# Expert routing: the rank and the marks of the experts not chosen move from VectorE to GpSimd

## Chip, core and metric

The kernel runs on one core of a Trainium2 chip. The metric is the time of one execution on the device in microseconds; what is quoted is the median of the runs shown. Moments of the trace are microseconds from the start of the profiled span.

## What is computed

Eight sequences of 512 tokens with 128 features pass six blocks in turn, each with a layer norm and a residual: a dense mixture of eight experts (F), an RWKV attention (R), F again, a top-1 mixture of experts (E), a causal attention (M), and E again. The change lies in the two E blocks:

```python
def _L1_ffn_ref(x, router_w, router_b, expert_w, expert_b):
    logits = jnp.einsum('bsd,ed->bse', x, router_w) + router_b
    probs = jax.nn.softmax(logits, axis=-1)
    weights = jnp.max(probs, axis=-1)
    top1 = jnp.argmax(probs, axis=-1)
    y_all = jnp.einsum('bsd,eod->bseo', x, expert_w) + expert_b
    y = jnp.take_along_axis(y_all, top1[:, :, None, None], axis=2)[:, :, 0, :]
    return y * weights[:, :, None]
...
x = x + 0.5 * _L1_ffn_ref(_layernorm(x, axis=-1), ...)
```

So for each token the expert with the largest logit is taken (the first one on a tie), and its output is scaled with its probability.

## The kernel before

Each engine has its own program, written out by hand; semaphores tie them together, and each engine runs its instructions in the order in which they stand. One sequence of 512 tokens is a batch b (0 to 7), and has four tiles k of 128 tokens. In an E block the work on a batch goes like this.

TensorE (`moe` under `block.tensor`) multiplies a tile with all eight experts into a pair of PSUM banks (`products`; three pairs rotate, and a tile's pair is free when the tile three before it has been picked), makes the logits of the next batch (`logits`), transposes the marks of the experts not chosen (`others`, line 2168), and adds to each tile's products the expert bias and a large negative number for each expert not chosen (`bias_and_others`, line 2158). VectorE then picks the chosen expert with a maximum over the eight experts (`pick_expert`, line 1655). ScalarE scales it with the probability (`weigh`, line 983), and GpSimd adds it to the residual (`add`, line 699).

VectorE's loop over batches holds, after the four picks of a batch: behind tile 0 the norm's statistics of batch b + 3 (`prep_bn`, line 1325) and `route` for batch b + 1 (the largest logit, line 1626, and the logits shifted by it, line 1628); behind tile 1 `select` for batch b + 1; behind tile 2 `statistics` (mean and variance, line 1331, the negated mean, line 1335, the variance plus epsilon, line 1336); behind tile 3 `invert_sum` (lines 1644 and 1647).

`select` is three instructions: the rank (line 1633: where the shifted logit is at least 0, the constant 8 - e, else 0; 32 columns), its maximum over the experts (line 1635), and the marks (line 1640: rank not equal to maximum, written in four copies, 128 columns). TensorE's `others` waits for the marks.

GpSimd's loop over batches holds `add(b - 1)`, `x_lower(b + 2)` (line 616: the low half of a normed batch, after ScalarE's `x_upper` has made the high half; SyncE then turns both by DMA), `prep_rstd(b + 3)` (line 612, a power) and `norm(b + 3)` (line 693, four instructions that use the negated mean and the reciprocal deviation).

In the first E block the loop on VectorE runs over all eight batches. In the second it runs from batch 1, as the first batch's routing and picks are woven into the end of the attention.

Of the kernel before, what the change touches and what calls it, by code (L numbers as in the profile page):

```python
# [9 lines left out]
ALU = mybir.AluOpType  # L10
# [13 lines left out]
W_UP = 2.0 ** 6  # L24
W_DOWN = 1.0 / W_UP

E_OUT = 2.0 ** 14
E_PUSH = 2.0 ** 16 - 2.0 ** 12
E_GROUP = 32
M_UP = 2.0 ** 12  # L30
# [48 lines left out]
def build(nc, x, ffn_router, ffn_w, lin, col, bias, con, half, big, out):  # L79
    with ExitStack() as ctx:  # L80
# [3 lines left out]
        def sem(name):  # L84
            return ctx.enter_context(nc.semaphore(name))
# [214 lines left out]
        def over(t, n, c):  # L300
# [29 lines left out]
            "e_logits_in_psum", "e_logits_shifted", "e_exp", "e_sum_inverse", "e_prob_ready", "e_not_chosen",  # L330
            "e_not_chosen_transposed", "e_not_chosen_rows")]
        s_erows_in, s_erows, s_ebias = sem("e_rows_loaded"), sem("e_rows_set"), sem("e_bias_rows_placed")
        s_estep = sem("e_routing_step")
        E_STEPS = 4

        def expert_banks(t):

# [271 lines left out]
        def _(pool):  # L609
# [74 lines left out]
            def moe(ph):  # L684
                n0, use = ph["n0"], ph["use"]
                t0 = use * NS

                def norm(bx):
                    n = n0 + SUB * bx
                    pool.wait_ge(s_rstd, n + SUB)  # L690
                    pool.wait_ge(s_xlo, n)
                    for q in range(SUB):
                        ins = pool.tensor_scalar(x_norm[:, q * P:(q + 1) * P], sub(x_tok, SUB * (bx % NB) + q), ln_neg[:, q:q + 1],
                                                 ln_rstd[:, q:q + 1], ALU.add, ALU.mult)
                    ins.then_inc(s_xn, SUB)

                def add(b):
                    pool.wait_ge(s_ez, t0 + SUB * (b + 1) + SUB)
                    pool.tensor_tensor(seq(x_tok, b), seq(x_tok, b), e_z[b % 2], ALU.add).then_inc(s_eadd, SUB)

                if use == 0:
                    begin(pool, ph["i"])
                    pool.memset(q_parts[:, 3 * S:4 * S], 0.0).then_inc(s_mset, 1)
                    pool.memset(k_parts[:, 3 * S:4 * S], M_UP).then_inc(s_mset, 1)
                    for v in v_aug:
                        pool.memset(v, 0.0).then_inc(s_mset, 1)
                    pool.wait_ge(s_mset, 4)
                    for v in v_aug:
                        pool.memset(by(v, SUB * H)[:, :, K:2 * K], 1.0).then_inc(s_mset, 1)

                last = NB + 2 if ph["next"] else NB
                if use:
                    prep_rstd(n0 + LEAD)
                    norm(2)
                    x_lower(n0 + LEAD)
                for b in range(NB):
                    if b:
                        add(b - 1)
                        if b + 2 < last:
                            x_lower(n0 + SUB * (b + 2))  # L720
                    if b + 3 < last:
                        prep_rstd(n0 + SUB * (b + 3))
                        norm(b + 3)
                if use == 0:
                    add(NB - 1)
# [596 lines left out]
        def _(dve):  # L1322
# [292 lines left out]
            def moe(ph, start, rest):  # L1615
                n0, use = ph["n0"], ph["use"]
                t0, b0 = use * NS, use * NB

                def step(b, k):

                    dve.wait_ge(s_estep, b * E_STEPS + k)

                def route(b):

                    dve.wait_ge(s_elg, b + 1)
                    dve.tensor_reduce(e_max, by(bank(7, 0, SUB * E), SUB), AX_X, ALU.max).then_inc(s_estep, 1)
                    step(b, 1)
                    dve.tensor_tensor(by(e_shift, SUB), by(bank(7, 0, SUB * E), SUB), over(e_max, SUB, E), ALU.subtract).then_inc(s_esh, 1)

                def select(b):  # L1630

                    dve.wait_ge(s_esh, b + 1)
                    dve.scalar_tensor_tensor(e_rank, e_shift, 0.0, con_("rev_index"), ALU.is_ge, ALU.mult).then_inc(s_estep, 1)  # L1633
                    step(b, 2)
                    dve.tensor_reduce(e_first, by(e_rank, SUB), AX_X, ALU.max).then_inc(s_estep, 1)
                    step(b, 3)
                    dve.wait_ge(s_eoutp, b)
                    rank = e_rank.rearrange("p (q o e) -> p q o e", q=SUB, o=1).to_broadcast([P, SUB, P // E_GROUP, E])
                    first = e_first.rearrange("p (q o c) -> p q o c", q=SUB, o=1).to_broadcast([P, SUB, P // E_GROUP, E])
                    dve.tensor_tensor(e_not.rearrange("p (q o c) -> p q o c", q=SUB, c=E_GROUP)[:, :, :, 0:E], rank, first, ALU.not_equal).then_inc(s_enot, 1)  # L1640

                def invert_sum(b):
                    dve.wait_ge(s_eexp, b + 1)
                    dve.tensor_reduce(e_sum, by(e_exp, SUB), AX_X, ALU.add).then_inc(s_estep, 1)
                    step(b, 4)
                    dve.wait_ge(s_eprob, b)
                    dve.reciprocal(e_rec, e_sum).then_inc(s_erec, 1)

                def pick_expert(t, k):

                    dve.wait_ge(s_ey, t + 1)
                    dve.wait_ge(s_ez, t + 1)
                    at = 2 * expert_banks(t)
                    experts = psum[:, at * BANK:(at + 2) * BANK]
                    dve.tensor_reduce(e_pick[:, k * P:(k + 1) * P], experts.rearrange("p (e c) -> p c e", e=E), AX_X, ALU.max).then_inc(s_epick, 1)  # L1655

                def add_picked(b, k):
                    dve.wait_ge(s_epick, t0 + SUB * b + k + 3)
                    dve.wait_ge(s_eprob, b0 + b + 1)
                    x_sub = sub(x_tok, SUB * b + k)  # L1660
                    dve.scalar_tensor_tensor(x_sub, e_pick[:, k * P:(k + 1) * P], e_prob[b % 2][:, k:k + 1], x_sub, ALU.mult, ALU.add).then_inc(s_elast, 1)

                def statistics(bx):
                    dve.wait_ge(s_xn, n0 + SUB * bx)
                    prep_aggr(n0 + SUB * bx, True)

                if use == 0 and start:
                    dve.wait_ge(s_erows, 3)
                    route(b0)
                    select(b0)  # L1670
                    invert_sum(b0)
                if use and start:
                    b, what = start
                    if what == "route":
                        route(b0 + b)
                    if what == "select":
                        select(b0 + b)
                    if what == "invert":
                        invert_sum(b0 + b)
                    if what == "spread":  # L1680
                        prep_bn(n0 + SUB * b, SUB * b)
                    if what == "statistics":
                        statistics(b)
                    if what in range(SUB):
                        pick_expert(t0 + SUB * b + what, what)
                if not rest:
                    return
                if use == 0:
                    begin(dve, ph["i"])

                last = NB + 2 if ph["next"] else NB
                for b in range(use, NB):
                    more = b < NB - 1
                    for k in range(SUB):
                        if not (use and b == 1 and k == 0):
                            pick_expert(t0 + b * SUB + k, k)
                        if use and not more:
                            add_picked(b, k)
                        if k == 0 and b + 3 < last:
                            if b + 3 >= NB:  # L1700
                                dve.wait_ge(s_eadd, t0 + SUB * (b + 4 - NB) + LEAD)
                            if use:
                                dve.wait_ge(s_mout, b + 4)
                            prep_bn(n0 + SUB * (b + 3), SUB * ((b + 3) % NB))
                        if k == 0 and more:
                            route(b0 + b + 1)
                        if k == 1 and more:
                            select(b0 + b + 1)
                        if k == 0 and not more and ph["next"] == ("M",):
                            attention(plan[ph["i"] + 1], 1, False)  # L1710
                        if k == 2 and b + 3 < last:
                            statistics(b + 3)
                        if k == 3 and more:
                            invert_sum(b0 + b + 1)
# [1159 lines left out]
```

## Time and profile before

| | us |
|---|---|
| median of three runs | 1586.47 |
| lowest, highest | 1585.89, 1592.25 |
| the profiled execution | 1587.52 |
| its span, from the first to the last instruction | 1585.8 |

Over the whole span TensorE is busy 96%, VectorE 80%, ScalarE 59% and GpSimd 59%; the granted TensorE clock is 0.993 of full speed. Those shares are averages over six blocks. The first E block lies at about 1186 to 1251 us of the span, the second at about 1519 to 1586. A window cut from one pick of tile 0 to the next is one batch of such a block; the windows give the busy time of each engine in it (PE, the matmuls of TensorE; PEld, its weight loads; DVE, VectorE; ACT, ScalarE; POOL, GpSimd; behind each the count of instructions), and the timelines the order of its instructions.

### The profile page before, as it was taken

What the parts mean: (1) busy time and instruction counts of PE and PEld (TensorE: products, weight loads), DVE (VectorE), ACT (ScalarE), POOL (GpSimd) and SP (SyncE); (2) the same over time, 40 slices, a digit from 0 to 9 for tenths busy, and PEclk for the clock granted to TensorE, in tenths of its full rate; (3) what the DMA queues carried; (4) which work ended last, traced back from release to release, by engine and by line L of the source; (5) the groups of instructions that cost most, each with busy time, mean ns of one, the idle gap of its engine ahead of it and who ended that gap; (6) DMA issues with size and microseconds to landing.
All of it is one profiled execution on the core that took longest, in us unless ns stands there. A gap on an engine that the chain in (4) does not pass through costs nothing. (4 is left out here: it accounts for less than half of the span.)

```text
span 1585.8 us, 43554 instructions
## 1 busy us (share of the span) xinstructions
PE 1527.1 (96%) x15760; PEld 910.0 (57%) x15760; DVE 1264.2 (80%) x2662; ACT 934.4 (59%) x1826; POOL 934.7 (59%) x806
## 2 busy tenths in 40 slices
PE   7999999999999899799999999999998899999998
PEld 4666666666666666566666666666663334444443
DVE  7976777777877788786776777768779889999968
ACT  6755555555655433365555555556553378888843
POOL 2865756657664299875756657657446334444454
PEclk9999999999999999999999999999999899999999
DMA  4300000000001243200000000000001212111112
GB/s 163 104 11 5 7 0 7 7 0 7 5 5 34 46 83 76 42 5 5 8 1 7 7 0 7 3 4 8 2 15 28 47 36 61 36 42 46 26 35 67
DMA packets 74636, 43.40 MB, mean 27 GB/s; under 512 B 54106, under 2 KB 71162, under 8 KB 74372
## 3 DMA queue, kind: packets, MB, share of 16 engines
q1 hardware_dynamic: 74500, 41.60, 10.9%
q8 instruction: 84, 1.38, 0.4%
q14 instruction: 52, 0.43, 0.1%
HBM read 10.47 MB, written 2.10 MB: 8 GB/s over the span
## 5 line engine op out<-in xcount | busy, mean ns | idle before, releaser
L642 POOL TENSOR_TENSOR scratch<-scratch 128x512 f16<-128x512 f32 x379 | 440.9, 1164 | 375.4 <-ACT scratch L850 375.0
L845 ACT ACTIVATE scratch<-psum 128x512 f32<-128x512 f32 x512 | 305.2, 597 | 398.0 <-PE psum L2008 397.1
L1420 DVE SCALAR_TENSOR_TENSOR scratch<-psum,scratch 128x512 f32<-128x512 f32 x512 | 352.4, 689 | 234.8 <-PE psum L2008 212.4
L2050 PE MATMUL psum<-ffn_down_hi,scratch 128*128 128x128 f16 x2048 | 369.3, 219 | 0.3
L2051 PE MATMUL psum<-ffn_down_lo,scratch 128*128 128x128 f16 x2048 | 369.4, 219 | 0.0
L2052 PE MATMUL psum<-ffn_down_hi,scratch 128*128 128x128 f16 x2048 | 369.4, 219 | 0.0
L850 ACT ACTIVATE scratch<-scratch 128x512 f16<-128x512 f32 x512 | 318.6, 622 | 9.0 <-DVE scratch L1420 8.9
L2050 PEld LDWEIGHTS psum<-ffn_down_hi,scratch 128*128 128x128 f16 x2048 | 200.3, 98 | 58.9 <-DVE scratch L1427 0.5
L2051 PEld LDWEIGHTS psum<-ffn_down_lo,scratch 128*128 128x128 f16 x2048 | 200.4, 98 | 58.1
L2052 PEld LDWEIGHTS psum<-ffn_down_hi,scratch 128*128 128x128 f16 x2048 | 200.4, 98 | 0.0
L2006 PE MATMUL psum<-x_hi,ffn_gate_hi 128*128 (+1 forms) x512 | 194.5, 380 | 1.5 <-ACT scratch L845 1.5
L2006 PE MATMUL psum<-x_hi,ffn_up_hi 128*128 (+1 forms) x512 | 194.1, 379 | 1.9 <-DVE scratch L1420 1.9
L2007 PE MATMUL psum<-x_lo,ffn_gate_hi 128*128 (+1 forms) x512 | 194.6, 380 | 0.0
L2008 PE MATMUL psum<-x_hi,ffn_gate_lo 128*128 (+1 forms) x512 | 194.4, 380 | 0.0
L2008 PE MATMUL psum<-x_hi,ffn_up_lo 128*128 (+1 forms) x512 | 194.0, 379 | 0.0
L2007 PE MATMUL psum<-x_lo,ffn_up_hi 128*128 (+1 forms) x512 | 194.0, 379 | 0.0
L635 POOL TENSOR_TENSOR scratch<-e_const,scratch 128x16 f32<-128x16 f32 x56 | 169.5, 3027 | 0.0
L1435 DVE SCALAR_TENSOR_TENSOR x_tok<-psum,scratch,x_tok 128x128 f32 (+1 forms) x512 | 143.0, 341 | 3.5 <-DVE scratch L1410 3.3
L1867 DVE TENSOR_REDUCE scratch<-psum 128x2 f32<-128x768 f32 (+1 forms) x192 | 120.6, 682 | 6.2 <-PE psum L2490 6.1
L1180 ACT ACTIVATE scratch<-psum 128x384 f32<-128x384 f32 x256 | 112.8, 493 | 20.1 <-PE psum L2477 19.9
L776 POOL TENSOR_SCALAR_AFFINE_SELECT scratch<-scratch 128x512 f32<-128x512 f32 x96 | 59.4, 634 | 77.5 <-ACT scratch L1180 77.4
L612 POOL TENSOR_TENSOR ln_rstd<-ln_var,neg_half 128x4 f32<-128x4 f32 x48 | 48.5, 1011 | 79.1 <-DVE ln_var L1336 77.7
(230 smaller groups left out, 2663.7 us busy)
## 6 DMA issues: line engine op xcount, KB each, us to landing
scratch<-scratch SPq DMA_DIRECT2D x96, 128.0 KB, 2.7
raw<-in_ffn_w_dram SPq DMA_DIRECT2D x8, 768.0 KB, 4.3
ffn_up_hi<-scratch SPq DMA_DIRECT2D x32, 128.0 KB, 2.8
x_tok<-in_x_dram SPq DMA_DIRECT2D x8, 256.0 KB, 6.8
out_dram<-x_tok SPq DMA_DIRECT2D x7, 256.0 KB, 2.3
raw<-in_lin_dram SPq DMA_DIRECT2D x1, 1092.0 KB
x_hi<-scratch SPq DMA_TRANSPOSE x46, 2.3
x_lo<-scratch SPq DMA_TRANSPOSE x46, 2.3
```

Of the source, the lines that this page charges most:

```text
L635: pool.tensor_tensor(lg_exp[:, c], e_const[:], lg_shift[:, c], ALU.pow).then_inc(s_exp, 1)
L642: pool.tensor_tensor(h_lo[r], h32[r], h_hi[r], ALU.subtract).then_inc(s_plo, 1)
L845: act.activation(gate_act[k % 2], bank(k % 2), ACT.Silu, scale=W_DOWN).then_inc(s_s, 1)
L850: act.activation(h_hi[k % HSLOTS], h32[k % HSLOTS], ACT.Copy).then_inc(s_hhi, 1)
L1420: dve.scalar_tensor_tensor(h32[k % HSLOTS], bank(5 + k % 2), W_DOWN, gate_act[k % 2], ALU.mult, ALU.mult).then_inc(s_h, 1)
L1435: ins = dve.scalar_tensor_tensor(x_sub, bank(2 + e % 2, n * P, (n + 1) * P), cw[:, n * E + e:n * E + e + 1], x_sub, ALU.mult, ALU.add)
L2006: pe.matmul(dst, lhs[0], rhs[0], start=first, stop=False)
L2007: pe.matmul(dst, lhs[0], rhs[1], start=False, stop=False)
L2008: return pe.matmul(dst, lhs[1], rhs[0], start=False, stop=last)
L2050: pe.matmul(dst, h_hi[r][:, cols], hi, start=k % FC == 0 and n == 0, stop=False, skip_group_check=True)
L2051: pe.matmul(dst, h_hi[r][:, cols], lo, start=False, stop=False, skip_group_check=True)
L2052: ins = pe.matmul(dst, h_lo[r][:, cols], hi, start=False, stop=k % FC == FC - 1 and n == SUB - 1, skip_group_check=True)
```

## The change

For batches 2 to 7 of each E block the rank and the marks are made by GpSimd, the rank in two instructions (the comparison, then the product with the constant), and VectorE keeps the maximum alone. For batches 0 and 1 `select` stays on VectorE. The marks are now the maximum minus the rank (0 for the chosen expert, 1 to 8 for the others), and `E_OUT` is 2^12 in place of 2^14. In GpSimd's loop the order becomes `rank(b + 1)`, `x_lower(b + 2)`, `not_chosen(b + 1)`, `add(b - 1)`, `prep_rstd(b + 3)`, `norm(b + 3)`; before, it was `add`, `x_lower`, `prep_rstd`, `norm`. New semaphores tie rank, maximum and marks together.

```diff
-E_OUT = 2.0 ** 14
+E_OUT = 2.0 ** 12
...
+        s_etop, s_erank, s_efirst = sem("e_at_top"), sem("e_ranked"), sem("e_first_found")
...
-        E_STEPS = 4
+        E_STEPS = 2
+
+        def mark_others(engine):
+            rank = e_rank.rearrange("p (q o e) -> p q o e", q=SUB, o=1).to_broadcast([P, SUB, P // E_GROUP, E])
+            first = e_first.rearrange("p (q o c) -> p q o c", q=SUB, o=1).to_broadcast([P, SUB, P // E_GROUP, E])
+            return engine.tensor_tensor(e_not.rearrange("p (q o c) -> p q o c", q=SUB, c=E_GROUP)[:, :, :, 0:E], first, rank, ALU.subtract)
...
+                def rank(b):
+                    pool.wait_ge(s_esh, b + 1)
+                    pool.wait_ge(s_efirst, b)
+                    pool.tensor_scalar(e_rank, e_shift, 0.0, None, ALU.is_ge).then_inc(s_etop, 1)
+                    pool.wait_ge(s_etop, b // NB * (NB - 2) + b % NB - 1)
+                    pool.tensor_tensor(e_rank, e_rank, con_("rev_index"), ALU.mult).then_inc(s_erank, 1)
+
+                def not_chosen(b):
+                    pool.wait_ge(s_efirst, b + 1)
+                    pool.wait_ge(s_eoutp, b)
+                    mark_others(pool).then_inc(s_enot, 1)
...
                 for b in range(NB):
+                    if b and b + 1 < NB:
+                        rank(use * NB + b + 1)
+                    if b and b + 2 < last:
+                        x_lower(n0 + SUB * (b + 2))
+                    if b and b + 1 < NB:
+                        not_chosen(use * NB + b + 1)
                     if b:
                         add(b - 1)
-                        if b + 2 < last:
-                            x_lower(n0 + SUB * (b + 2))
                     if b + 3 < last:
                         prep_rstd(n0 + SUB * (b + 3))
                         norm(b + 3)
...
+                def first_of(b):
+
+                    dve.wait_ge(s_erank, b + 1)
+                    dve.wait_ge(s_enot, b)
+                    dve.tensor_reduce(e_first, by(e_rank, SUB), AX_X, ALU.max).then_inc(s_efirst, 1)
+
                 def select(b):
 
                     dve.wait_ge(s_esh, b + 1)
-                    dve.scalar_tensor_tensor(e_rank, e_shift, 0.0, con_("rev_index"), ALU.is_ge, ALU.mult).then_inc(s_estep, 1)
-                    step(b, 2)
-                    dve.tensor_reduce(e_first, by(e_rank, SUB), AX_X, ALU.max).then_inc(s_estep, 1)
-                    step(b, 3)
+                    dve.scalar_tensor_tensor(e_rank, e_shift, 0.0, con_("rev_index"), ALU.is_ge, ALU.mult).then_inc(s_erank, 1)
+                    first_of(b)
+                    dve.wait_ge(s_efirst, b + 1)
                     dve.wait_ge(s_eoutp, b)
...
+                    mark_others(dve).then_inc(s_enot, 1)
...
-                        if k == 1 and more:
-                            select(b0 + b + 1)
+                        if k == 1 and more and b == 0:
+                            select(b0 + 1)
+                        if k == 1 and more and b:
+                            first_of(b0 + b + 1)
```

## Rows read from the trace of the kernel before

**Rows 1.** The page's first line.
```profile
span 1585.8 us, 43554 instructions
```

**Rows 2.** Windows of single batches: stretch, length, busy us of each engine, clock, DMA, GB/s.
```profile
1203.25:1210.88 7.63, 6.83 (x50) 2.93 (x49) 7.42 (x22) 2.83 (x9) 5.09 (x8) 1.00 0.16 37
...
1233.78:1243.09 9.31, 6.83 (x50) 2.93 (x49) 7.52 (x23) 3.16 (x10) 6.77 (x12) 1.00 0.13 28
...
1250.66:1257.93 7.27, 5.78 (x51) 2.77 (x52) 6.11 (x10) 0.40 (x1) 1.26 (x1) 0.71 0.41 93
...
1563.12:1570.73 7.61, 6.87 (x50) 2.85 (x49) 6.54 (x13) 3.15 (x10) 4.17 (x7) 1.00 0.24 69
1570.73:1577.65 6.92, 6.83 (x50) 2.93 (x50) 5.85 (x12) 2.43 (x7) 1.26 (x2) 1.00 0.10 38
```

**Rows 3.** The chain that ended last, in order of time: start us, us, what.
```profile
1207.76 1.23 DVE scratch L1655
```

**Rows 4.** Timeline of VectorE, one middle batch: start us, us, instruction, operands, count.
```profile
1205.49 0.19 DVE L1628 TENSOR_TENSOR scratch<-psum,scratch 128x32 f32<-128x32 f32 x1
1205.60 1.21 DVE L1655 TENSOR_REDUCE scratch<-psum 128x128 f32<-128x1024 f32 x1
1206.73 0.56 DVE L1633 SCALAR_TENSOR_TENSOR scratch<-scratch,con_sb 128x32 f32<-128x32 f32 x1
1207.33 0.19 DVE L1635 TENSOR_REDUCE scratch<-scratch 128x4 f32<-128x32 f32 x1
1207.55 0.29 DVE L1640 TENSOR_TENSOR raw<-scratch 128x128 f16<-128x128 f32 x1
1207.76 1.22 DVE L1655 TENSOR_REDUCE scratch<-psum 128x128 f32<-128x1024 f32 x1
...
1209.30 0.17 DVE L1335 TENSOR_SCALAR ln_neg<-ln_mv 128x4 f32<-128x4 f32 x1
1209.37 0.16 DVE L1336 TENSOR_SCALAR ln_var<-ln_mv 128x4 f32<-128x4 f32 x1
1209.44 1.22 DVE L1655 TENSOR_REDUCE scratch<-psum 128x128 f32<-128x1024 f32 x1
```

**Rows 5.** Timeline of GpSimd, the same batch; idle time before, with its releaser, in brackets.
```profile
1204.86 1.27 POOL L699 TENSOR_TENSOR x_tok<-x_tok,scratch 128x512 f32<-128x512 f32 x1
1206.10 1.15 POOL L616 TENSOR_TENSOR scratch<-x_norm,scratch 128x512 f16<-128x512 f32 x1
1209.68 1.02 POOL L612 TENSOR_TENSOR ln_rstd<-ln_var,neg_half 128x4 f32<-128x4 f32 x1 [2.44 <-DVE ln_var L1336]
1210.80 1.73 POOL L693 TENSOR_SCALAR x_norm<-x_tok,ln_neg,ln_rstd 128x128 f32<-128x128 f32 x4
```

**Rows 6.** Timeline of TensorE, the same batch.
```profile
1208.18 0.39 PE L2168 MATMUL psum<-half_sb,raw 128*128 128x128 f16 x4
1209.03 0.39 PE L2006 MATMUL psum<-scratch,x_hi 128*128 128x512 f16 x1 [0.47 <-DVE scratch L1655]
...
1210.43 0.39 PE L2158 MATMUL psum<-raw,scratch 32*128 32x512 f16 x4
```

**Rows 7.** Groups by line, GpSimd: a memset of 16 columns; busy us, mean ns.
```profile
L619 POOL MEMSET e_const<- 128x16 f32 x1 | 0.1, 111 | 0.0
```

**Rows 8.** Timelines of VectorE and of GpSimd, 484 to 486 us.
```profile
485.06 0.49 DVE L1336 TENSOR_SCALAR ln_var<-ln_mv 128x4 f32<-128x4 f32 x1
...
484.37 1.16 POOL L642 TENSOR_TENSOR scratch<-scratch 128x512 f16<-128x512 f32 x1 [2.49 <-ACT scratch L850]
```

**Rows 9.** Timeline of TensorE's weight loads, batch 7 of the second stage.
```profile
1575.13 0.42 PEld L2168 LDWEIGHTS psum<-half_sb,raw 128*128 128x128 f16 x4
```

**Rows 10.** Timeline of TensorE, end of the first expert stage.
```profile
1241.25 0.39 PE L2006 MATMUL psum<-scratch,x_hi 128*128 128x512 f16 x1 [2.15 <-DVE scratch L1655]
```

**Rows 11.** Timelines of GpSimd and TensorE, batch 1 of the second stage.
```profile
1534.08 1.73 POOL L693 TENSOR_SCALAR x_norm<-x_tok,ln_neg,ln_rstd 128x128 f32<-128x128 f32 x4
...
1537.25 0.40 PE L2168 MATMUL psum<-half_sb,raw 128*128 128x128 f16 x4
```

More of the change, by code:

```diff
@@ L1628, in route @@
                     dve.tensor_tensor(by(e_shift, SUB), by(bank(7, 0, SUB * E), SUB), over(e_max, SUB, E), ALU.subtract).then_inc(s_esh, 1)
+                def first_of(b):
+                    dve.wait_ge(s_erank, b + 1)
+                    dve.wait_ge(s_enot, b)
+                    dve.tensor_reduce(e_first, by(e_rank, SUB), AX_X, ALU.max).then_inc(s_efirst, 1)
                 def select(b):
                     dve.wait_ge(s_esh, b + 1)
-                    dve.scalar_tensor_tensor(e_rank, e_shift, 0.0, con_("rev_index"), ALU.is_ge, ALU.mult).then_inc(s_estep, 1)
-                    step(b, 2)
-                    dve.tensor_reduce(e_first, by(e_rank, SUB), AX_X, ALU.max).then_inc(s_estep, 1)
-                    step(b, 3)
+                    dve.scalar_tensor_tensor(e_rank, e_shift, 0.0, con_("rev_index"), ALU.is_ge, ALU.mult).then_inc(s_erank, 1)
+                    first_of(b)
+                    dve.wait_ge(s_efirst, b + 1)
                     dve.wait_ge(s_eoutp, b)
-                    rank = e_rank.rearrange("p (q o e) -> p q o e", q=SUB, o=1).to_broadcast([P, SUB, P // E_GROUP, E])
-                    first = e_first.rearrange("p (q o c) -> p q o c", q=SUB, o=1).to_broadcast([P, SUB, P // E_GROUP, E])
-                    dve.tensor_tensor(e_not.rearrange("p (q o c) -> p q o c", q=SUB, c=E_GROUP)[:, :, :, 0:E], rank, first, ALU.not_equal).then_inc(s_enot, 1)
+                    mark_others(dve).then_inc(s_enot, 1)
                 def invert_sum(b):
@@ L1644, in invert_sum @@
                     dve.tensor_reduce(e_sum, by(e_exp, SUB), AX_X, ALU.add).then_inc(s_estep, 1)
-                    step(b, 4)
+                    step(b, 2)
                     dve.wait_ge(s_eprob, b)
```

## Prediction

> **What bounds the kernel now.** I read the page first: the span is 1585.8 us [rows 1], inside a profiled execution of 1587.52 us. The sum below is made against that span; the median of the three runs, 1586.47, is 1.05 us under the profiled execution, and I take the saving off the median unchanged. Then the windows, cut at the pick of tile 0 of successive batches in the two expert stages: in a middle batch of 7.63 us VectorE is busy 7.42, TensorE 6.83 and GpSimd 5.09 [rows 2]. The chain of waits runs through VectorE's picks there [rows 3]. The timeline of VectorE for that batch has no idle time on any line [rows 4], that of GpSimd waits 2.44 us for VectorE's variance [rows 5], and that of TensorE waits 0.47 us for a pick [rows 6]. So the order on VectorE sets the length of a middle batch, and TensorE is close behind.
>
> I write moments as an offset from the pick of tile 0, the start of the stretch at 1203.25. Before [rows 4]: shift 2.24 to 2.43, pick of tile 1 at 2.35, rank at 3.48, maximum at 4.08, marks next, pick of tile 2 at 4.51, negated mean at 6.05, variance at 6.12, pick of tile 3 at 6.19, next batch at 7.63. The rank takes 0.56 us and ends at 1207.29, 0.04 after GpSimd's subtraction for x_lower, which runs from 1206.10 for 1.15 us [rows 4, 5]: VectorE's instruction with two SBUF inputs stood still behind GpSimd's.
>
> **VectorE: three instructions become one.** The maximum now starts where the rank did, at 3.48, if the rank is ready. From such a small instruction to the next pick takes 0.11 us (shift to pick of tile 1 [rows 4]), so tile 2 is picked at 3.59 in place of 4.51: 0.92 us a batch are taken away, the stall included. With nothing else the rest follows: negated mean 5.13, pick of tile 3 at 5.27, next batch at 6.71.
>
> **GpSimd: three instructions more, in another order.** Its batch was add 1.27, x_lower 1.15, rstd 1.02 and norm 1.73 us [rows 5]. It now runs rank (two instructions), x_lower, marks, add, rstd, norm. Their prices are not in the trace. For the 32-column ones the nearest rows are a memset of 16 columns, 0.11 us [rows 7], and one quarter of the norm, 128 columns, 0.43 us [rows 5]; the add's 2.5 ns a column (1.27/512) puts them near the lower end, and I take 0.19 and 0.17. The marks write 128 columns: from 0.32 (128 x 2.5 ns) to 1.15 (the 512-column instruction, if the repeating patterns cost that much); I take 0.40, near the norm's quarter, as the column count is the same.
>
> GpSimd starts 0.15 us after VectorE's result (variance ends 1209.53, rstd starts 1209.68 [rows 4, 5]) and 0.10 after its own (rstd to norm [rows 5]). So: first half of the rank 2.58 to 2.77, second 2.87 to 3.04, ready before VectorE wants it at 3.48. x_lower 3.04 to 4.19; in front of it only the rank's new wait for the shift is queued, and the norm before it ended by about 1.6. Marks 4.19 to 4.59: they wait for the maximum, which ended at 3.67. Add 4.59 to 5.86. The variance comes later than that, so rstd and norm still wait for VectorE and not for GpSimd. All of it is some 5.9 us in a batch of over 7: GpSimd does not become the bound by its sum. The add and the marks move behind x_lower, whose transposes by DMA keep their place in SP's queue and start within 0.2 us of where they did (x_lower ended 4.00 after a pick of tile 0, now 4.19), a batch before they are used.
>
> **What is late next: the negated mean.** At 5.13 VectorE issues two tensor_scalar instructions of 4 columns, SBUF to SBUF, and GpSimd is now inside the add, where before it was idle. The same line with GpSimd busy elsewhere: the variance issued at 485.06 took 0.49 us and ended at 485.55, with a GpSimd subtraction running until 485.53 [rows 8]. So the negated mean ends about 5.88, the variance behind it, and tile 3 is picked at 5.90 instead of 5.27. The next batch starts at 6.71 + 0.63 = 7.34. The moved add so gives back two thirds of the saving.
>
> **TensorE's floor.** Tile 1's pick begins at 2.35, lasts 1.21 and ends at 3.56 [rows 4]; behind it TensorE runs the products that it frees and then, at 4.93, the transposes of the marks [rows 6]. These moments stay. The marks are there at 4.59. The four weight loads of the transposes take 0.42 us when nothing waits [rows 9], so I give them 0.35 before the next products, 5.28; from products to bias 1.40 and from bias to the pick of the next batch 0.45 [rows 6]: 7.13. VectorE's 7.34 is later and holds.
>
> **Sum.** A middle batch saves 7.63 - 7.34 = 0.29. First expert stage, batches 1 to 5: 5 x 0.29 = 1.45. In batch 6 the products of the last batch wait 2.15 us for the pick of tile 3 [rows 10], so only its shift from 6.19 to 5.90 counts: 0.30. Second stage: in batch 1 GpSimd is still in the norm, from 1534.08 to 1535.81, when the rank could start, and the marks end near 1538.2 (1535.81 + 0.46 rank, x_lower held by ScalarE's copy to about 1537.8, 0.40), where TensorE took them at 1537.25 [rows 11]; with a negation held too, I count a loss of 0.4 (0.2 to 0.7). Batches 2 to 4: 0.87. Batch 5 (7.61) has no statistics and goes to what batch 6, short of the same work, shows: 6.92 [rows 2], 0.7; batch 6 itself about 0.1. Together 1.45 + 0.30 - 0.4 + 0.87 + 0.8 = 3.0 us. Span 1582.8; median 1586.47 - 3.0 = 1583.5. The constant E_OUT, semaphore counts and batch 0's select (still on VectorE) cost nothing: same instructions.
>
> **Rivals.**
> 1. The negation is not held, because VectorE's small instructions get in early or the add comes later than I think. Then TensorE's floor of 7.13 decides: 5 x 0.50, batch 6 0.92, second stage -0.2 + 1.5 + 0.8, together 5.5: 1581.0. For it: the hold needs an overlap, and three durations that no row shows decide where the add lies. Against: the add would have to end 0.7 us earlier, or begin 0.55 us later, to miss it. If also TensorE's transposes cost less than 0.35, the batch nears 6.71, 9 us in all, 1577.5.
> 2. Slower: GpSimd's three instructions are dear. At 0.43, 0.43 and 0.54 (the norm's quarter, and a quarter more for the marks) the rank is ready at 3.6, x_lower ends 4.69, marks 5.23, add 6.50; VectorE's negation, at 5.25, is held to 6.52 and the batch lasts 7.98. The point from which it decides: the add must end after 6.15 for the batch to exceed 7.63, so the three must take over 1.05 us in place of my 0.76. Loss: 5 x 0.35 + 0.35 (batch 6) + 1.0 (second stage, batch 1) + 3 x 0.35 - 0.3 = 3.9: 1590.4. For it: no row shows these forms. Against: the memset and the cost per column. If the marks cost 1.15 as well, they end at 5.84, the negation is held by them and the variance behind the add to 7.11: 8.57 a batch, some 0.94 lost in each, 1596. On GpSimd the trace shows 1.15 us for 512 columns with two inputs [rows 5], against 0.29 for VectorE's marks of 128 columns (1207.55 to 1207.84, between the maximum and the next pick [rows 4]). The Trainium skill (GPSIMD Engine Reference, Engine selection) advises VectorE for elementwise work and calls GpSimd about twice as slow on two inputs; by that rule the three would take an estimated 0.38, 0.38 and 0.58, which is this rival's 1590.4, and by the price per column above it is my 1583.5. No run here shows these small forms on GpSimd.
> 3. The change does not do what it says: the expert stage is shorter, and the attention behind it gives it back. In its opening the granted clock is 0.71 on average [rows 2], a mix of its two levels, 1.2 and 2.4 GHz, some 10 us after TensorE had stood idle for 2.15 us [rows 10]. The stretch at the lower level may fall on other work when the stage before it is shorter. Then 1.4 us of the first stage remain or go: 1585.5, either side by 2.
>
> **How the numbers follow.** Forecast 0.45 (1582 to 1585), rival 1 0.2, rival 2 0.2, rival 3 0.15. The range runs from between rivals 1 and its far end to rival 2: 1579.0 to 1590.5. A measurement of this kernel can tell about 0.5%, 7.9 us, from no change: faster than 1578.5 is rival 1's far end only, 0.05; slower than 1594.4 is rival 2's far end, 0.05; the rest, 0.90, within.
>
> **What would show it.** Right: picks of tile 0 about 7.34 us apart; line 1633's successor gone from VectorE's middle batches, the maximum 0.1 us ahead of tile 2's pick with no idle time; the negated mean at 0.7 to 0.8 us instead of 0.17, ending with GpSimd's add; marks ending before TensorE's products do. Wrong: a negated mean still at 0.17 (rival 1); VectorE idle before the maximum, or the marks' transposes waiting for GpSimd (rival 2); a shorter stage with the span unchanged (rival 3). The whole is wrong if GpSimd's rank or marks cost over half a microsecond each.

## The result, and the profile after

The changed kernel takes 1584.48 us (median of 22 runs, 1579.7 to 1588.17); the kernel before took 1587.62 in its 22 runs beside it (1585.89 to 1592.82). The ratio is 0.9976, with a 95% interval of 0.9967 to 0.9985: 3.8 us less, 2.4 to 5.2; the two medians lie 3.1 us apart. The three runs from which the prediction started have a median 1.15 us under that of the 22. The profiled execution took 1585.47 us.

The page's first line, against [rows 1]:

```profile
span 1583.7 us, 43594 instructions
```

Windows cut as in [rows 2], from the pick of tile 0 of one batch to that of the next: a middle batch and batch 6 of the first expert stage, then batches 5 and 6 of the second.

```profile
1201.20:1208.50 7.30, 6.73 (x50) 2.93 (x49) 7.16 (x20) 2.95 (x9) 6.03 (x11) 1.00 0.17 38
1230.42:1239.39 8.97, 6.78 (x50) 2.92 (x49) 7.25 (x20) 3.28 (x10) 7.70 (x14) 1.00 0.13 29
...
1562.08:1568.92 6.84, 6.78 (x50) 2.85 (x49) 5.44 (x11) 3.27 (x10) 4.92 (x9) 1.00 0.27 63
1568.92:1575.58 6.66, 6.66 (x50) 2.92 (x50) 5.46 (x9) 2.54 (x7) 2.54 (x5) 1.00 0.17 63
```

The middle batch went from 7.63 us to 7.30. VectorE runs two instructions fewer, but is still busy for 7.16 of the 7.30 us. GpSimd runs three more and has 1.27 us to spare.

The timeline of VectorE in that batch, against [rows 4]:

```profile
1203.45 0.19 DVE L1650 TENSOR_TENSOR scratch<-psum,scratch 128x32 f32<-128x32 f32 x1
1203.55 1.21 DVE L1680 TENSOR_REDUCE scratch<-psum 128x128 f32<-128x1024 f32 x1
1204.68 0.18 DVE L1656 TENSOR_REDUCE scratch<-scratch 128x4 f32<-128x32 f32 x1
1204.78 1.21 DVE L1680 TENSOR_REDUCE scratch<-psum 128x128 f32<-128x1024 f32 x1
1205.91 0.37 DVE L1353 BATCH_NORM_AGGREGATE ln_mv<-ln_stat 128x2 f32<-128x6 f32 x4
1206.31 0.77 DVE L1357 TENSOR_SCALAR ln_neg<-ln_mv 128x4 f32<-128x4 f32 x1
1207.00 0.16 DVE L1358 TENSOR_SCALAR ln_var<-ln_mv 128x4 f32<-128x4 f32 x1
1207.07 1.21 DVE L1680 TENSOR_REDUCE scratch<-psum 128x128 f32<-128x1024 f32 x1
```

And that of GpSimd, against [rows 5]:

```profile
1203.72 0.31 POOL L710 TENSOR_SCALAR scratch<-scratch 128x32 f32<-128x32 f32 x1 [0.84 <-DVE scratch L1650]
1204.11 0.25 POOL L712 TENSOR_TENSOR scratch<-scratch,con_sb 128x32 f32<-128x32 f32 x1
1204.31 1.16 POOL L622 TENSOR_TENSOR scratch<-x_norm,scratch 128x512 f16<-128x512 f32 x1
1205.42 0.41 POOL L340 TENSOR_TENSOR raw<-scratch 128x128 f16<-128x128 f32 x1
1205.78 1.28 POOL L705 TENSOR_TENSOR x_tok<-x_tok,scratch 128x512 f32<-128x512 f32 x1
1207.30 1.04 POOL L618 TENSOR_TENSOR ln_rstd<-ln_var,neg_half 128x4 f32<-128x4 f32 x1 [0.24 <-DVE ln_var L1358]
```

On VectorE only the maximum (line 1656) is left between the picks of tiles 1 and 2, and it finds its rank ready: there is no idle time. Tile 2 is picked 3.58 us after tile 0, where it was 4.51. Then the negated mean (line 1357), 0.17 us before, takes 0.77 and ends at 1207.08; GpSimd's add ends at 1207.06. So 0.6 of the 0.93 us gained are lost again, in one instruction of four columns.

Against [rows 6], TensorE's timeline around the marks' transposes (line 2195):

```profile
1206.13 0.39 PE L2195 MATMUL psum<-half_sb,raw 128*128 128x128 f16 x4
1206.35 0.38 PE L2033 MATMUL psum<-scratch,x_hi 128*128 128x512 f16 x1
```

The transposes start 4.93 us after the pick of tile 0, as before, and wait for nothing; the marks were there 0.3 us earlier.

One middle batch, that from 1215.80, is an experiment by itself. VectorE stands still for 0.24 us before the pick of tile 1 there, for a cause that the trace does not show, and reaches the negated mean later:

```profile
1221.25 0.44 DVE L1357 TENSOR_SCALAR ln_neg<-ln_mv 128x4 f32<-128x4 f32 x1
```

It takes 0.44 us in place of 0.77, and the batch lasts 7.31 us like the others: the pause is lost in the time that VectorE would have waited for the add.

Batch 1 of the second stage, the one for which a loss was forecast, against [rows 11]. VectorE:

```profile
1535.85 0.19 DVE L1656 TENSOR_REDUCE scratch<-scratch 128x4 f32<-128x32 f32 x1 [0.69 <-POOL scratch L712]
...
1537.48 0.17 DVE L1357 TENSOR_SCALAR ln_neg<-ln_mv 128x4 f32<-128x4 f32 x1
1537.56 1.27 DVE L1358 TENSOR_SCALAR ln_var<-ln_mv 128x4 f32<-128x4 f32 x1
```

TensorE and GpSimd in the same batch:

```profile
1537.64 0.40 PE L2195 MATMUL psum<-half_sb,raw 128*128 128x128 f16 x4 [0.95 <-POOL raw L340]
```

```profile
1533.47 1.75 POOL L699 TENSOR_SCALAR x_norm<-x_tok,ln_neg,ln_rstd 128x128 f32<-128x128 f32 x4
1535.18 0.31 POOL L710 TENSOR_SCALAR scratch<-scratch 128x32 f32<-128x32 f32 x1
...
1537.18 0.40 POOL L340 TENSOR_TENSOR raw<-scratch 128x128 f16<-128x128 f32 x1
1537.54 1.27 POOL L705 TENSOR_TENSOR x_tok<-x_tok,scratch 128x512 f32<-128x512 f32 x1
```

GpSimd is in the norm until 1535.2. VectorE waits 0.69 us for its rank, TensorE 0.95 us for its marks, and the variance meets the add and takes 1.27 us. The batch went from 9.47 to 10.03 us.

Batch by batch, the first stage (batches 1 to 6) went from 47.35 to 45.50 us: 0.20 + 4 x 0.33 (one of them 0.32) + 0.34 = 1.85. The second went from 46.89 to 45.43: -0.56 + 3 x 0.33 + 0.77 + 0.26 = 1.46. Together 3.31 us.

### The profile page after: what moved, and what is told of

It reads as the page before. It is cut to its first block and busy times, and to the rows that moved or that the text cites. A ratio compares the mean times of both kernels' runs of the same rounds, so it can differ in the third digit from the quotient of the medians.

```text
span 1583.7 us, 43594 instructions
## 1 busy us (share of the span) xinstructions
PE 1528.2 (96%) x15760; PEld 909.8 (57%) x15760; DVE 1260.2 (80%) x2638; ACT 936.7 (59%) x1826; POOL 947.0 (60%) x842
## 5 line engine op out<-in xcount | busy, mean ns | idle before, releaser
L1449 DVE TENSOR_TENSOR scratch<-scratch 128x512 f16<-128x512 f32 x133 | 90.5, 680 | 2.0 <-ACT scratch L872 1.9
```

## The experiments

The theory: GpSimd's add, now beside VectorE's two small tensor_scalar instructions, holds the first of them until it ends, and that decides the middle batch. Its rivals: TensorE's floor is what holds the batch; the change of GpSimd's order, not the work that moved, is what made the gain; the attention takes the first stage's saving back.

**Add last.** The add goes behind rstd and norm, away from VectorE's statistics.

```diff
-                    if b:
-                        add(b - 1)
                     if b + 3 < last:
                         prep_rstd(n0 + SUB * (b + 3))
                         norm(b + 3)
+                    if b:
+                        add(b - 1)
```

> The changed kernel with the add moved behind the norm in GpSimd's loop, nothing else. Theory (the hold): the negated mean is held because GpSimd is in the add at 5.1 us of the batch. With the add behind the norm GpSimd is idle there, so the negated mean takes 0.17 us again, the pick of tile 3 follows at about 5.25 and a middle batch falls from 7.30 to TensorE's floor, which the changed kernel's batches without statistics put at 6.66 to 6.84 and which I work out as 6.97 with statistics; the two expert stages together shorten by 3 to 3.5 us against the changed kernel. Rival (TensorE already sets the changed kernel's batch): 7.30 stays and the negated mean's length does not matter. Rival (GpSimd's total sets it): 7.30 stays or grows, as the add at the end of the loop would now delay the next rank.

1582.17 us, ratio 0.9966 (0.9953 to 0.9978). The middle batch, then VectorE in it:

```profile
1202.26:1209.26 7.00, 6.67 (x50) 2.94 (x50) 6.67 (x20) 3.06 (x9) 6.00 (x11) 1.00 0.18 40
```

```profile
1207.39 0.17 DVE L1357 TENSOR_SCALAR ln_neg<-ln_mv 128x4 f32<-128x4 f32 x1
1207.47 0.16 DVE L1358 TENSOR_SCALAR ln_var<-ln_mv 128x4 f32<-128x4 f32 x1
...
1209.26 1.22 DVE L1680 TENSOR_REDUCE scratch<-psum 128x128 f32<-128x1024 f32 x1 [0.19 <-PE psum L2185]
```

The negated mean is back at 0.17 us, with the same instructions on both engines and only the add elsewhere. The batch is 7.00 us, not the 6.71 that the prediction worked out for VectorE alone: the pick of tile 0 now waits 0.19 us for TensorE's bias (line 2185). The batch with the same pause of 0.24 us before the pick of tile 1 lasts 7.32 us here, as no hold is left to take it up. So the hold decides the changed kernel, and TensorE's floor lies right behind it.

**Add later.** An extra subtraction of 128 columns into a tile that nobody reads, between the marks and the add, so that the hold ends later. GpSimd's sum of work grows; VectorE's does not.

```diff
+                    if b and b + 1 < NB:
...
+                        pool.tensor_tensor(spare[:], con_("distance"), con_("later"), ALU.subtract).then_inc(s_spare, 1)
...
                     if b:
                         add(b - 1)
```

> The changed kernel with one more GpSimd instruction between the marks and the add: a subtraction of two constants, 128 columns into a spare tile that nobody reads, about 0.40 us. The marks are as early as before, only the add is later. Theory (the hold): the add ends 0.37 later, so the negated mean lasts about 1.1 us and a middle batch grows one for one, from 7.30 to 7.67; in batches 5 and 6 of the second stage, without statistics, nothing changes. Should VectorE's first small instruction get in between the spare one and the add, the second is held instead and the batch is the same 7.67. Rival (TensorE sets it): 7.30 stays, as TensorE gets the marks at the same moment. Rival (GpSimd's total): GpSimd has some 0.8 us idle in a batch, so 7.30 stays.

1586.32 us, ratio 0.9989 (0.9978 to 1.0); the middle batches of the first stage last 7.70 to 7.73 us. VectorE, then GpSimd:

```profile
1207.82 1.19 DVE L1364 TENSOR_SCALAR ln_neg<-ln_mv 128x4 f32<-128x4 f32 x1
```

```profile
1207.30 0.46 POOL L746 TENSOR_TENSOR spare<-con_sb 128x128 f16<-128x128 f32 x1
1207.71 1.27 POOL L708 TENSOR_TENSOR x_tok<-x_tok,scratch 128x512 f32<-128x512 f32 x1
```

0.41 us later on GpSimd (the add starts 0.41 after the extra instruction) is 0.42 more in VectorE's negation (0.77 to 1.19) and 0.41 more in the batch. GpSimd waits 0.24 us for VectorE's variance here as in the changed kernel, so its own work is not the bound.

**The order alone.** The kernel before, with GpSimd's x_lower ahead of the add as in the change, but all of the choice still on VectorE.

```diff
+                    if b and b + 2 < last:
+                        x_lower(n0 + SUB * (b + 2))
                     if b:
                         add(b - 1)
-                        if b + 2 < last:
-                            x_lower(n0 + SUB * (b + 2))
```

> The kernel before with one edit: in GpSimd's loop x_lower stands ahead of the add. Rank, maximum and marks all stay on VectorE. Theory (the hold): any VectorE instruction with two SBUF inputs waits for the GpSimd tensor_tensor that is running. x_lower would run from about 2.45 to 3.6 and the add to 4.85; the rank (3.48) is held to about 3.65 and the marks (4.1) to about 4.9, so tile 2 is picked at 4.9 instead of 4.51 and a middle batch grows from 7.63 to about 8.0: some 4 us in all. Rival (the order is neutral, only the sum of the work on an engine counts): 7.63 stays.

1593.43 us, ratio 1.0038 (1.0025 to 1.0051); the middle batches last 8.16 us (8.00 in batch 1). VectorE, then GpSimd:

```profile
1205.71 0.31 DVE L1633 SCALAR_TENSOR_TENSOR scratch<-scratch,con_sb 128x32 f32<-128x32 f32 x1
...
1206.28 1.07 DVE L1640 TENSOR_TENSOR raw<-scratch 128x128 f16<-128x128 f32 x1
```

```profile
1204.82 1.15 POOL L616 TENSOR_TENSOR scratch<-x_norm,scratch 128x512 f16<-128x512 f32 x1 [0.95 <-ACT scratch L829]
1205.93 1.27 POOL L699 TENSOR_TENSOR x_tok<-x_tok,scratch 128x512 f32<-128x512 f32 x1
```

The rank is held for less (0.31 us for 0.56), but the marks, 0.29 before, take 1.07 and end 0.15 us after the add. The new order by itself costs half a microsecond a batch (8.16 for 7.63): the gain comes from the work that moved.

**Marks on VectorE.** The change without its second half: GpSimd ranks, VectorE takes the maximum and writes the marks.

```diff
-                    if b and b + 1 < NB:
-                        not_chosen(use * NB + b + 1)
...
                             first_of(b0 + b + 1)
...
+                            mark_others(dve).then_inc(s_enot, 1)
```

> The changed kernel with the marks back on VectorE, behind the maximum; only the rank is on GpSimd. Theory (the hold): VectorE's marks at 3.70 have two SBUF inputs and are held by x_lower until about 4.29; tile 2 is picked at 4.33 in place of 3.58. The add then runs from 4.25 to 5.5, before the negated mean at 5.9, which takes 0.17 again. A middle batch lasts 6.71 + 0.75 = 7.45, between the two kernels. Rival (the hold costs nothing to marks, they take 0.29): tile 2 at 3.9, the negated mean held until 5.5, a batch of 7.0.

1586.91 us, ratio 0.9999 (0.9989 to 1.001); the middle batches last 7.45 to 7.48 us. VectorE, then GpSimd:

```profile
1206.17 0.72 DVE L340 TENSOR_TENSOR raw<-scratch 128x128 f16<-128x128 f32 x1
...
1208.35 0.17 DVE L1355 TENSOR_SCALAR ln_neg<-ln_mv 128x4 f32<-128x4 f32 x1
```

```profile
1205.59 1.16 POOL L622 TENSOR_TENSOR scratch<-x_norm,scratch 128x512 f16<-128x512 f32 x1
1206.70 1.31 POOL L705 TENSOR_TENSOR x_tok<-x_tok,scratch 128x512 f32<-128x512 f32 x1
```

The hold moved: the negation is free at 0.17 us, and the marks now take 0.72 and end 0.14 us after x_lower. The stages are 0.91 and 0.31 us shorter than before, by which 1.2 us were due; the measured 0.2 has an interval of 1.6 to either side and holds both this and nothing.

**One stage at a time.** The change in the first expert stage only, then in the second only, each with the former order and select in the other.

```diff
+        def on_pool(use, b):
+            return use == 0 and 0 < b < NB - 1
...
-                        if k == 1 and more and b:
...
+                        if k == 1 and on_pool(use, b):
                             first_of(b0 + b + 1)
```

> The change in the first expert stage alone; in the second, rank, marks and the old order stay as in the kernel before. Theory (the saving of a stage reaches the end): the first stage shortens from 47.35 to 45.5 us between the first picks of batches 1 and 7, the second stays at 46.9; the time falls by 1.9 us, 0.9988. Rival (the attention gives the saving of the first stage back): the stage is shorter, the attention longer by as much whenever its stretches at the lower clock fall the same way, and the time stays, 1.0000.

1586.62 us, ratio 0.9988 (0.9974 to 1.0001). The first stage is 1.85 us shorter, the second as before (47.01).

> The change in the second expert stage alone. Theory (the saving of a stage reaches the end): the first stage keeps its 47.35 us, the second falls from 46.9 to 45.4, with batch 1 longer by 0.56 and batches 2 to 6 shorter; nothing but the last picks comes behind it, so the time falls by 1.5 us, 0.9991. Rival (the attention gives back): this stage lies behind the attention, so its saving is the whole saving of the change, and this run is as fast as the whole change, 0.9976.

1586.49 us, ratio 0.9994 (0.9983 to 1.0005). The second stage is 1.73 us shorter. The first is 0.88 longer in this profile, though nothing in it was changed: over 1235 to 1250 us the granted clock is 0.89 here and 1.00 in the kernel before.

The rival wanted this run as fast as the whole change, 0.9976; its interval leaves that out. The run with the first stage alone can't decide by itself, as its interval holds both 0.9988 and 1.0000. The two savings add up to 0.0018, against 0.0024 for the whole, each with an interval of over 0.001 to either side: that the attention takes the whole of the first stage's saving back is spoken against, that it takes a part is not settled.

**Both faults mended.** The add last, and the choice in batch 1 of the second stage left on VectorE, where GpSimd starts late.

```diff
+        def on_pool(use, b):
+            return use < b < NB - 1
...
-                    if b:
-                        add(b - 1)
                     if b + 3 < last:
                         prep_rstd(n0 + SUB * (b + 3))
                         norm(b + 3)
+                    if b:
+                        add(b - 1)
```

> The add behind the norm, and in batch 1 of the second stage select back on VectorE, where GpSimd is still in the norm when the rank could start. Theory (the hold, and a late GpSimd in that batch): middle batches 7.00 as with the add moved alone; batch 1 of the second stage, 9.47 us in the kernel before, 10.03 in the changed one and 9.52 with the add moved, falls to about 8.7, as VectorE's marks are no longer held by an add (0.78 in the kernel before). Time against the kernel before: stages shorter by 3.7 and 3.7 us, 0.9953. Rival (that batch waits for the tail of the attention on TensorE or ScalarE): it stays at 9.5 and the time is that of the add moved alone, 0.9966.

1580.12 us, ratio 0.9954 (0.9938 to 0.9969): the lowest of all, though the interval overlaps that of the add last alone. In the kernel before the marks of batch 1 of the second stage were held behind the add:

```profile
1536.13 1.07 DVE L1640 TENSOR_TENSOR raw<-scratch 128x128 f16<-128x128 f32 x1
```

VectorE in that batch now:

```profile
1532.12 0.18 DVE L1667 SCALAR_TENSOR_TENSOR scratch<-scratch,con_sb 128x32 f32<-128x32 f32 x1
1532.33 0.19 DVE L1662 TENSOR_REDUCE scratch<-scratch 128x4 f32<-128x32 f32 x1
1532.55 0.29 DVE L345 TENSOR_TENSOR raw<-scratch 128x128 f16<-128x128 f32 x1
```

No instruction is held, and the batch takes 8.70 us (9.47 before, 10.03 with the change, 9.52 with the add last alone). The middle batches are at 6.99 to 7.07, but for the one with the pause (7.33).

**The change once more,** beside these:

> The changed kernel as it is, in the same rounds as the three others, to compare them with it. Theory (the hold): middle batches 7.30, negated mean 0.77, 0.9976 of the kernel before, slower than with the add moved by some 3 us. Rival (TensorE sets its batch): as fast as the version with the add moved and select on VectorE in batch 1.

1584.22 us, ratio 0.9978 (0.9967 to 0.9988), middle batches 7.30, stages 45.52 and 45.20 us.

The shortening of the two stages in one profile and the whole's saving (1 less the ratio, times 1588 us) go together. The stages of the order alone and of the second stage only hold some time at a lower clock (0.89 over 1235 to 1250 us):

```
                      first + second stage     whole, 95% interval
the change                1.85 + 1.46 = 3.3      3.8  (2.4 to 5.2)
add last                  3.67 + 2.91 = 6.6      5.4  (3.5 to 7.5)
add later                -0.59 + 0.87 = 0.3      1.7  (0 to 3.5)
marks on VectorE          0.91 + 0.31 = 1.2      0.2  (-1.6 to 1.7)
first stage only          1.85 - 0.12 = 1.7      1.9  (-0.2 to 4.1)
both faults mended        3.67 + 3.64 = 7.3      7.3  (4.9 to 9.8)
order alone              -4.50 - 2.42 = -6.9    -6.0  (-8.1 to -4.0)
second stage only        -0.88 + 1.73 = 0.9      1.0  (-0.8 to 2.7)
the change once more      1.83 + 1.69 = 3.5      3.5  (1.9 to 5.2)
```

## Why the prediction came out as it did

**What carried it.** The step that cut the forecast from 9 us to 3, the negated mean held by the moved add, is shown by two runs, one that takes the hold away (7.00 us) and one that lengthens it (7.70 to 7.73). It was to end 5.88 us after the pick of tile 0 and ended 5.88 after it; the batch was to last 7.34 and lasts 7.30. The Trainium skill (Advanced Engine Details and Errata, VectorE Performance Modes, Mode Summary) says that VectorE's second SBUF port is shared with GpSimd and that GpSimd's instructions and those of VectorE that use both ports block each other. The trace agrees for VectorE's side, 0.17 us becoming 0.77, 1.19 or 1.27 with where the add lies; that VectorE blocks GpSimd in turn no run here shows.

**GpSimd's prices.** Here a term was mis-sized. The rank was taken at 0.19 and 0.17 us and measured 0.31 and 0.25: both lie about midway between the bounds that were taken from the memset (0.11) and the norm's quarter (0.43), where a place near the lower one was chosen. The marks, at 0.40, measured 0.41. This did no harm, for two reasons. The rank began 0.06 earlier than put, and it had 0.4 us in hand before the maximum wanted it; it was ready at 3.16 in place of 3.04. And the records of successive instructions on GpSimd overlap by some 0.05, so that x_lower, marks and add came within 0.08 us of their places. That the add ended at 5.86, to the hundredth where it was put, is in part luck: two errors, dearer ranks and overlaps that were not counted, took each other away. The three sum to 0.97 us, near the 1.05 from which rival 2 was to decide, but its other sign, an add that ends after 6.15, was missed by 0.29 us. By the rule of the Trainium skill quoted there (GPSIMD Engine Reference, Engine selection) they were put at an estimated 0.38, 0.38 and 0.58, though the first half of the rank reads one tensor and the rule is for two. No instruction here took that long: the two with two inputs took 0.25 and 0.41 us, 1.4 times VectorE's 0.18 for the rank and 0.29 for the marks when nothing holds them.

**TensorE's floor.** The second mis-sized term. It was put at 7.13 and is 7.00: the next products start 0.22 us after the transposes, not 0.35. The four weight loads still take 0.43 us in the changed kernel's record, but they start at 1205.92, beside the last product ahead of them, and end beside the transposes, at 1206.35, when the next products start. So their time was not added to that of the transposes. Weight loads for line 2195:

```profile
1205.92 0.43 PEld L2195 LDWEIGHTS psum<-half_sb,raw 128*128 128x128 f16 x4
```

With the add last the same steps can be read where TensorE does hold the batch, from the pick at 1202.26 to that at 1209.26:

```profile
1207.43 0.38 PE L2033 MATMUL psum<-scratch,x_hi 128*128 128x512 f16 x1
...
1208.82 0.40 PE L2185 MATMUL psum<-raw,scratch 32*128 32x512 f16 x4
```

From products to bias it is 1.39 us and from bias to pick 0.44. The 0.45 of the prediction came out by luck: the pick that it was read from stood behind VectorE's own work, and the trace shows no wait before it.

The floor was wrong by 0.35 less 0.22, 0.13 us. Rival 1 used that floor, so its batch would have been 7.00. The error hid behind the hold, and only the run with the add last shows it. That rival's further step, a batch near 6.71 if the transposes cost less, did not come about: they do cost less, and TensorE's bias still sets 7.00.

**Batch 1 of the second stage.** The loss was put at 0.4 (0.2 to 0.7) and is 0.56. That GpSimd comes late from the norm was right. The wait of the maximum for the rank (0.69 us) was not named, and it is the variance that is held, by the whole length of an add, where a negation was expected: the negated mean was issued 0.06 us ahead of the add.

**The last batches.** Batches 5 and 6 of the second stage gave 0.77 and 0.26 where 0.7 and 0.1 stood; batch 6 of the first gave 0.34 for 0.30, batch 1 of the first 0.20 for 0.29. With 0.33 in place of 0.29 in the others, and 0.56 in place of 0.4 lost in batch 1 of the second stage, the sum is 3.31 us for 3.0; the errors have both signs.

**The starting point.** 1583.5 was 1586.47 less 3.0. The median of 22 runs before is 1587.62; from there the same 3.0 give 1584.6, beside the 1584.48 measured. The forecast's miss of 1.0 us lies thus in the main in the starting point. How near the saving itself was can't be told so finely: it is 3.1 us by the medians, 3.3 by the stages of one profile and 3.8, from 2.4 to 5.2, by the ratio.

**The attention (rival 3).** In the profile of the changed kernel the stretch from the first pick of the first stage's last batch to the first pick of the second stage is 3.09 us longer (280.16 for 277.07), as that rival would have it. The opening does not show it: over 1250 to 1285 us, in windows of 5 us, the granted clock misses 8.5 us of full speed before (the sum of 5 x (1 - clock)) and 8.6 with the change. The difference lies at the attention's end. Windows of that, in the kernel before, in the changed kernel, and in the changed kernel run again:

```profile
1495.00:1530.00 35.00, 33.73 (x322) 14.52 (x321) 21.32 (x63) 24.90 (x59) 16.53 (x26) 1.00 0.06 13
```

```profile
1495.00:1530.00 35.00, 34.13 (x297) 13.87 (x290) 18.91 (x59) 22.99 (x54) 15.27 (x24) 0.90 0.08 15
```

```profile
1495.00:1530.00 35.00, 33.74 (x321) 14.67 (x319) 21.23 (x63) 23.45 (x55) 16.57 (x26) 1.00 0.08 17
```

The first profile of the change has a granted clock of 0.90 there, a part of the stretch at 1.2 GHz in place of 2.4; the other profile of the same kernel has 1.00. TensorE's longest wait from 1470 us to the fall is 0.61 us, and the other two profiles have the same one. So the fall is not what the change does to every execution, but the profile with the first stage alone has it too (0.90).

The ten profiles on record tell more. The stretch between the stages lasts from 273.98 to 280.22 us in them, and its granted clock misses 3.4 to 12.0 us of full speed, by the same sum. Without that 268.6 us are left in the kernel before and 267.8 to 268.3 in the five whose first stage is 1.8 us or more shorter. So what these five have more, 0.97 to 3.15 us, is time at the lower clock. It does not come with every shorter first stage: with the marks on VectorE, 0.91 us shorter there, the stretch misses 5.1 us and lasts 274.41. But the profile of the kernel before, with 0.993 over its span, is not a usual one: its 55 runs beside the experiments have a mean of 0.9917. Beside that stand 0.9917 with the first stage alone, 0.9917 with the add last and 0.9920 with both faults mended, three kernels with the shorter first stage and no less clock. The change itself has 0.9906 in its first 22 runs and 0.9910 in the 12 later ones, which would be 1 to 2 us of full speed (an estimate, 0.0007 to 0.0011 of 1585 us).

So that the attention gives the first stage's saving back as a rule is not borne out. The middle of the rival's range, 1585.5, is a ratio of 0.9994 against the median it was taken from, and both measurements of the change leave it out (0.9967 to 0.9985, 0.9967 to 0.9988); its lower end, 1583.5, is the forecast itself. Whether the change as a whole loses a part to the clock stays open.

## What to carry to other kernels

Work that is moved to another engine's queue shifts what was in that queue, and the new neighbour can cost more than the work: here 0.6 of 0.93 us were lost because an add of GpSimd came to lie beside an instruction of four columns on VectorE. Before such a move, lay both queues side by side in time and put GpSimd's long two-input instructions where VectorE reads PSUM or reduces; then look which engine is next, since here TensorE's floor was only 0.3 us away. And look at the first pass of each loop by itself, where the helper may still be busy with other work.

## What the runs showed of the hardware that was not expected

- A VectorE tensor_scalar on 128 x 4 values, 0.17 us, takes 0.77, 1.19 or 1.27 us when GpSimd's tensor_tensor runs, and ends within 0.03 us of it. Of two such in a row only one is held: if the first gets in ahead of the add, the second takes the wait (0.17, then 1.27). The marks on VectorE, a tensor_tensor on 128 x 128 values, are held too and end 0.14 to 0.16 us after GpSimd's instruction.
- The maximum (a reduction from SBUF, 0.18 us during x_lower) and the aggregation of statistics (0.37 us during the add) are not held.
- On GpSimd 32 columns cost 0.31 and 0.25 us, 128 columns 0.41 and 512 columns 1.16 to 1.28: from 128 to 512 some 2 ns a column, below that a fixed part of about 0.2 us. Its two instructions for the rank take 0.56 us, for which VectorE's one takes 0.18 when nothing holds it.
- One kernel's executions lie some 8 us apart, and the granted clock goes with the time: of the 31 runs of the kernel before beside the last four experiments (1585.4 to 1593.5 us), the five with a mean clock of 0.988 average 1592.8 us and the eight with 0.994 average 1586.1.
